# A graph network on one core: edge records padded per node, and dense matrices from two row tiles of TensorE

### Which function is being tuned?

```python
h = relu(layernorm(x)); x = x + segment_sum(edge_weight[:, None] * h[src], dst)          # layer 0
h = relu(layernorm(x)); msg = relu([h[src], h[dst], edge_attr_2] @ mW1 + mb1) @ mW2 + mb2
x = x + update(h, segment_mean(msg, dst))                                                 # layer 1
h = relu(layernorm(x)); x = x + relu(segment_sum(edge_weight[:, None] * (h @ W)[src], dst) + bias)   # layer 2
h = relu(layernorm(x))
for l in range(3):                                                                        # layer 3
    h = gelu(ln(gelu(ln((segment_sum(h[src] + edge_attr_128, dst) + h) @ W1[l].T)) @ W2[l].T) + h)
x = x + h
```

### Which lines change?

The host lays the edges out as records of three words (source, target, weight), padded to whole rows, and hands over the last target of every row of 128 and of every row of 256. The kernel's own copies of sources, targets and weights go. The search compares with 832 ends instead of 1,664 and gathers rows of 256. Each node of a pair has a run of its own, 64 records and one more, which is gathered as whole records; the second run's start follows from the count of the first. The work goes in five chunks of five columns. The attribute gathers and their split move from behind the build into the preparation, the subtraction from GpSimd to VectorE. In the build a node of a pair is told by the half of the partitions that its edges lie on: two products of 64 rows and 49 columns, each in its own row tile of TensorE and its own PSUM bank, stand for one of 128 rows and 98 columns. Weights of a group come first, then the block products, then the counts.

```diff
 WN = 2
-WCOLS = WN * BLOCKS
-QW = 4
-RING = 4
-GROUPS = WPB // QW
 HW = 8
+HCOLS = HW * BLOCKS
 HOTS = WPB // HW
-WPAD = 4 * -(-WCOLS // 4)
+WPAD = 4 * -(-BLOCKS // 4)
+HALF = P // WN
+RUN = HALF + 1
+SUP = 2 * P
+WCH = 5
+WGC = WG // WCH
...
# GpSimd, preparation
-            for g in range(SG):
-                for rows, to in ((src_rows, RS), (dst_rows, RD), (w_rows, RW)):
-                    pool.indirect_dma_start(to[:, g, :], None, rows, ...)
-            pool.wait_ge(tw_ready, 1)
-            for g in range(WG):
-                pool.indirect_dma_start(TD[:, g * P:(g + 1) * P], None, dst_rows, ...)
-            pool.wait_ge(wstart_ready, 1)
-            for g in range(WG):
-                for rows, to, n in ((src_rows, SR, P), (dst_rows, DR, RUN), (w_rows, WR, P)):
-                    pool.indirect_dma_start(to[:, g * n:(g + 1) * n], None, ...)
+            for j in range(WCH):
+                pool.wait_ge(tw_ready, j + 1)
+                for g in chunk_of(j):
+                    pool.indirect_dma_start(TD[:, g * SUP:(g + 1) * SUP].bitcast(I32), None, dst_rows, ...)
+            pool.wait_ge(steps_ready, 1)
+            for g in range(SG):
+                pool.indirect_dma_start(RS[:, g, :, :]..., None, rec.rearrange("t c r -> t (c r)"), ...)
+            for g in range(SG):
+                pool.indirect_dma_start(AT[:, g * 2 * P:(g + 1) * 2 * P], None, attr2.rearrange("e (c a) -> (e c) a", a=1), ...)
+            pool.wait_ge(td_counted, 1)
+            for j in range(WN):
+                for k in range(WCH):
+                    pool.wait_ge(wstart_ready, j * WCH + k + 1)
+                    for g in chunk_of(k):
+                        pool.indirect_dma_start(RB[:, g, j, :, :]..., None, rec.rearrange("t c r -> (t c) r"), ...)
...
# VectorE, preparation: one run of a node
+            for j in range(WN):
+                for k in range(WCH):
+                    dve.wait_ge(chunk_in[k], 16 * WGC * (j + 2))
+                    for g in range(k * WGC, (k + 1) * WGC):
+                        own = RB[:, g, j, :, 1]
+                        last = dve.tensor_scalar(own, own.bitcast(I32), wnode[:, j, g:g + 1], None, ALU.is_equal, ALU.add, accum_out=held[:, j, g:g + 1])
+                    link(last)
+                    if j + 1 < WN:
+                        link(dve.tensor_tensor(chunk(tw, k), chunk(tw, k), chunk(held[:, j, :], k), ALU.add))
+                        dve.tensor_copy(chunk(wstart[:, j + 1, :], k), chunk(tw, k)).then_inc(wstart_ready, 1)
...
# TensorE, the build
             def windows(b, par, products):
-                for q in range(GROUPS):
-                    g, half = q // 2, q % 2
+                def halves(hots, part, pair, w, g, start, stop):
+                    for half in range(WN):
+                        rows = slice(half * HALF, (half + 1) * HALF)
+                        mm = pe.matmul(PP[pair][:, half, w * BLOCKS:(w + 1) * BLOCKS], OA[rows, g % HSLOTS, 0, w, :], hots[rows, g % HSLOTS, part, w, 0:BLOCKS],
+                                       start=start, stop=stop, tile_position=(half * HALF, 0))
+                    return mm
+
+                for g in range(HOTS):
                     pe.wait_ge(hot_ready, (b + 2) * HOTS + g + 1)
-                    pe.wait_ge(count_out, b * GROUPS + q + 1)
-                    pe.wait_ge(group_out, b * GROUPS + q + 1)
-                    for j in range(QW):
-                        w = half * QW + j
-                        one = OA[:, g % HSLOTS, 0, w, :]
-                        pe.matmul(PS[q % 2][:, j * WCOLS:(j + 1) * WCOLS], one, OR[:, g % HSLOTS, 0, w, 0:WCOLS], start=True, stop=True)
+                    pe.wait_ge(group_out, b * HOTS + g + 1)
+                    for w in range(HW):
                         for k in range(PARTS):
-                            mm = pe.matmul(PS[4 + q % 4][:, j * WCOLS:(j + 1) * WCOLS], one, OW[:, g % HSLOTS, k, w, 0:WCOLS],
-                                           start=(k == 0), stop=(k == PARTS - 1))
+                            mm = halves(OW, k, 2 + g % 2, w, g, k == 0, k == PARTS - 1)
                     mm.then_inc(group_ps, 1)
-                    products(q)
+                    products(g)
+                    pe.wait_ge(count_out, b * HOTS + g + 1)
+                    for w in range(HW):
+                        mm = halves(OR, 0, 0, w, g, True, True)
+                    mm.then_inc(count_ps, 1)
...
# ScalarE, the build
-                for q in range(GROUPS):
-                    act.wait_ge(group_ps, b * GROUPS + q + 1 + RING)
-                    for pair, to, done in ((q % 2, CB[par], count_out), (4 + q % 4, WB[par], group_out)):
-                        act.activation(..., PS[pair][:, 0:QW * WCOLS].rearrange("p (w h j) -> p h w j", w=QW, j=WN), ACT.Copy).then_inc(done, 1)
+                def copy_group(to, pair, g, done):
+                    act.activation(..., PP[pair][:, :, 0:HCOLS].rearrange("p j (w h) -> p h w j", w=HW), ACT.Copy).then_inc(done, 1)
+                for g in range(HOTS):
+                    act.wait_ge(group_ps, b * HOTS + g + 1)
+                    copy_group(WB[par], 2 + g % 2, g, group_out)
+                    act.wait_ge(count_ps, b * HOTS + g + 3)
+                    copy_group(CB[par], 0, g, count_out)
```

More of the change, by code:

```diff
@@ L65, with build_gnn @@
 WG = -(-WINDOWS // P)
-QW = 4
-RING = 4
-GROUPS = WPB // QW
 HW = 8
+HCOLS = HW * BLOCKS
 HOTS = WPB // HW
 HSLOTS = 2
-WPAD = 4 * -(-WCOLS // 4)
+WPAD = 4 * -(-BLOCKS // 4)
 BF16 = mybir.dt.bfloat16
 NP = BLOCKS * P
-RUN = P + 1
+HALF = P // WN
+RUN = HALF + 1
+SUP = 2 * P
+SUPS = TROWS * P // SUP
+WCH = 5
+WGC = WG // WCH
 SPECIAL = TROWS
-assert BODIES * U == STEPS and CHUNKS * CHUNK + 1 == BLOCKS and CHUNKS % 2 == 0 and TROWS >= TILES
-def build_gnn(nc, x, src, dst, weight, attr128, attr2, mW1, mb1, mW2, mb2, uW1, ub1, uW2, ub2, gamma, beta,
+assert WCH * WGC == WG and BODIES * U == STEPS and CHUNKS * CHUNK + 1 == BLOCKS and CHUNKS % 2 == 0 and TROWS >= TILES
+def build_gnn(nc, x, rec, dst_rows, ends, sup_ends, attr128, attr2, mW1, mb1, mW2, mb2, uW1, ub1, uW2, ub2, gamma, beta,
               W2g, bias2g, L3W1T, L3b1, L3g1, L3be1, L3W2T, L3b2, L3g2, L3be2, out):
@@ L150, in build_gnn @@
         WW = BIG[:, 2 * NP - WINDOWS:2 * NP]
[L152 to L160, removed]
+        TD = ACCf[:, 0:WG * SUP]
+        RB = ACCf[:, 0:WG * WN * RUN * 3].rearrange("p (g j c r) -> p g j c r", j=WN, c=RUN, r=3)
+        TJ = BIG[:, 0:WGC * SUPS].rearrange("p (k c) -> p k c", c=SUPS)
+        DLBI = BIG[:, WGC * SUPS:(WGC + 1) * SUPS].bitcast(I32)
+        DLB = BIG[:, (WGC + 1) * SUPS:(WGC + 2) * SUPS]
+        LOF = BIG[:, 0:WG * P].rearrange("p (g j c) -> p g j c", j=WN, c=HALF)
+        CODEF = BIG[:, WG * P:2 * WG * P].rearrange("p (g j c) -> p g j c", j=WN, c=HALF)
+        WF = T1f[:, NP - WG * P:NP].rearrange("p (g j c) -> p g j c", j=WN, c=HALF)
         def hots(flat, slots, c):
@@ L221, in build_gnn @@
         w2i = sb("w2i", [P, WG], I32)
-        w2 = sb("w2", [P, WG])
+        wnode = sb("wnode", [P, WN, WG])
         tw = sb("tw", [P, WG])
         twi = sb("twi", [P, WG], I32)
-        wstart = sb("wstart", [P, WG], I32)
+        wstart = sb("wstart", [P, WN, WG], I32)
+        held = sb("held", [P, WN, WG])
         over = sb("over", [P, WG])
@@ L229, in build_gnn @@
         iotab = sb("iotab", [P, P], BF16)
+        iotab1 = sb("iotab1", [P, P], BF16)
         thr = sb("thr", [P, BLOCKS - 1])
@@ L250, in build_gnn @@
         cn = sb("cn", [P, BLOCKS])
[L253 to L256, removed]
+        RS = BIG[:, 2 * NP - SG * 3 * P:2 * NP].rearrange("p (g c r) -> p g c r", c=P, r=3)
+        RELF = BIG[:, 0:SG * P].rearrange("p (g c) -> p g c", c=P)
+        SRCF = BIG[:, SG * P:2 * SG * P].rearrange("p (g c) -> p g c", c=P)
         cmp = T2[:, 2 * SG * P:2 * SG * P + SG * (BLOCKS - 1)].rearrange("p (g b) -> p g b", b=BLOCKS - 1)
-        SRCF = T2[:, SG * P:2 * SG * P].rearrange("p (g c) -> p g c", c=P)
-        PS = [ctx.enter_context(nc.psum_tensor(f"ps{k}", [P, 512], FP32)) for k in range(8)]
+        PP = [ctx.enter_context(nc.psum_tensor(f"ps{k}", [P, 2, 512], FP32)) for k in range(4)]
+        PS = [PP[k // 2][:, k % 2, :] for k in range(8)]
         waits_passed = sem("waits_passed")
@@ L426, in build_gnn @@
         ONE = 2 * F
-        ROWS_PARTS = 13
         WCOPIES = 3 * -(-WG // 4)
@@ L433, in _ @@
         def _(sp):
+            sp.dma_start(DLBI, sup_ends.broadcast_to([P, SUPS])).then_inc(dlb_in, 16)
+            sp.dma_start(dlasti[:, :], ends).then_inc(dlast_in, 16)
             sp.dma_start(X[:, 0:BLOCKS - 1, :], x[0:(BLOCKS - 1) * P, :].rearrange("(b p) f -> p b f", p=P)).then_inc(x_in, 16)
@@ L473, in _ @@
                 sp.dma_start(to, of).then_inc(weights_in, 16)
+            sp.wait_ge(consts, 5)
             sp.dma_start(step_tab[:, 0:AHEAD], iotai[0:2, 0:AHEAD]).then_inc(step_rows_out, 16)
@@ L582, in _, with chunk_of @@
```

(188 more changed lines are left out.)

88 lines of the change are left out of this document (22 added, 66 removed).

### What did one profiled run look like?

One profiled execution on the slowest core, in us unless ns is written; L12 is line 12 of the kernel. 1 busy time (PEld: TensorE's weight loads), 2 busy tenths in 40 slices (PEclk: granted clock), 3 DMA queues, 4 the chain that ended last, 5 costly groups with the idle time before them and its releaser, 6 DMA issues.

```text
span 6167.9 us, 139094 instructions
## 1 busy us (share of the span) xinstructions
PE 5101.8 (83%) x43398; PEld 4289.7 (70%) x43398; DVE 3155.2 (51%) x8955; ACT 1816.0 (29%) x3898; POOL 1965.9 (32%) x2176
## 2 busy tenths in 40 slices
PE   0079999999388888888888888399959998997997
PEld 0079999999377777777777776399946664664664
DVE  4189999998255555555555555500023443433334
ACT  1055555555211111111111112100024444444444
POOL 2621111111377777777777773000000000000000
PEclk8599999999699999999999999699979998998998
DMA  3134444454354555555555552177734434443443
GB/s 68 43 141 204 187 208 198 187 212 196 115 134 131 133 130 133 133 133 133 132 131 133 132 130 67 60 294 292 292 128 166 167 136 148 166 158 126 158 165 125
DMA packets 467318, 944.36 MB, mean 153 GB/s; under 512 B 111429, under 2 KB 398647, under 8 KB 429575
## 3 DMA queue, kind: packets, MB, share of 16 engines
q1 hardware_dynamic: 310295, 753.73, 33.5%
q0 software_dynamic: 58320, 119.99, 8.0%
q10 hardware_dynamic: 98640, 69.90, 4.7%
HBM read 692.71 MB, written 253.12 MB: 153 GB/s over the span
## 4 chain that ended last, share of the span: by engine, by line
PE 64%; POOL 11%; issue 10%; DMA 5%; DVE 4%; ACT 3%; DVEq 2%; ACTq 1%; SPq 0%; POOLq 0%
PE ps L1051 19%; PE ps L918 9%; POOL BIG L674 9%; PE ps L940 9%; PE ps L903 6%; PE ps L1009 4%; PE ps L1019 4%; PE ps L1007 4%; DMA BIG<-table,IDX 4%; PE ps L901 2%; DVEq L366 1%; POOL ACC L597 1%; PE ps L1067 1%; PE ps L1066 1%; PE ps L1081 1%
## 5 line engine op out<-in xcount | busy, mean ns | idle before, releaser
L674 POOL DMA_INDIRECT BIG<-table,IDX x1664 | 1614.9, 970 | 586.3 <-issue 541.0
L1351 DVE TENSOR_TENSOR ACC<-ACC,ps 128x257 f32 x1664 | 702.6, 422 | 569.0 <-PE ps L1019 547.0
L1007 PE MATMUL ps<-T,BIG 128*128 x3328 | 704.3, 295 | 335.4 <-DMA BIG<-table,IDX 193.9
L1007 PEld LDWEIGHTS ps<-T,BIG 128*128 128x128 f32 x3328 | 550.3, 203 | 440.0 <-issue 429.9
L1019 PE MATMUL ps<-BIG 128*128 128x257 f32 x3328 | 813.5, 387 | 0.0
L1009 PE MATMUL ps<-BIG,ident 128*128 128x128 f32 x3328 | 782.6, 319 | 0.0
L1051 PE MATMUL ps<-BIG 128*128 128x384 bf16 x3675 | 616.8, 329 | 131.1 <-DVE BIG L1290 131.1
L918 PE MATMUL ps<-H,ACC 128*128 128x128 f32 x4802 | 690.6, 284 | 0.0
L1019 PEld LDWEIGHTS ps<-BIG 128*128 128x128 f32 x3328 | 619.9, 197 | 75.1 <-DVE ACC L1351 0.3
L903 PE MATMUL ps<-T,BIG 128*128 128x98 bf16 x9408 | 632.8, 206 | 0.0
L1259 DVE TENSOR_TENSOR T<-BIG 128x800 bf16<-128x800 bf16 x1176 | 628.1, 588 | 0.0
(11 more groups left out here) (201 smaller groups left out, 5805.5 us busy)
## 6 DMA issues: line engine op xcount, KB each, us to landing
weight_mat<-ACC SPq DMA_DIRECT2D x49, 3136.0 KB, 9.3
BIG<-weight_mat SPq DMA_DIRECT2D x49, 3136.0 KB, 10.2
BIG<-count_mat SPq DMA_DIRECT2D x75, 1568.0 KB, 6.6
REL_WT<-count_mat SPq DMA_DIRECT2D x72, 1568.0 KB, 6.4
BIG<-in_edge_attr SPq DMA_DIRECT2D x1664, 64.0 KB
count_mat<-BIG SPq DMA_DIRECT2D x49, 1568.0 KB, 12.8
BIG<-rel_tab ACTq DMA_DIRECT2D x416, 128.0 KB
BIG<-table,IDX POOLq DMA_INDIRECT x1664
```

Of the source, the lines that this page charges most:

```text
L674: pool.indirect_dma_start(G[:, q * QUAD + u, :], None, tables[1], bass.IndirectOffsetOnAxis(ap=IDX[:, q, u:u + 1], axis=0)).then_inc(gathe ...
L1007: pe.matmul(to, DT[:, q % 2, u * P:(u + 1) * P], T1[:, b[q * QUAD + u], :], start=True, stop=False)
L1351: dve.tensor_tensor(to, to, PS[4 + u][:, 0:2 * F + 1], ALU.add).then_inc(slots_free, 1)
```

### What were the times without the change?

| | before |
|---|---|
| time, median of 3 runs | 6167.52 us (6166.14 to 6169.82) |
| the profiled execution: its time, its span | 6169.7 us, 6167.9 us |
| busy over the span: PE, DVE, ACT, POOL | 83%, 51%, 29%, 32% |
| busy within 500 to 900 us (the build): PE, DVE, ACT, POOL | 380.83, 366.62, 232.06, 64.12 us of 400 |
| granted TensorE clock within 500 to 900 us | 1.00 |
| within 100 to 200 us (the preparation): PE, DVE, ACT, POOL | 0.00, 61.94, 0.00, 27.29 us of 100 |

### Faster or slower?

New time over old: 1.0074, so slower.

The changed kernel takes 6213.22 us (median of 8 runs, 6209.34 to 6220.16) against 6167.89 us for the kernel before, run beside it: a ratio of 1.0074, interval 1.0063 to 1.0085. It is 45 us slower, where 5860 us was forecast.

What follows compares the result with a forecast made beforehand. TensorE was taken to bound the build, with VectorE and ScalarE staying below it. 6167 - 137 (build) - 135 (preparation) - 35 (attribute gathers behind the build) gave about 5860 us, range 5730 to 6050 us.

Steps and rivals of the forecast that it cites:

- Products of 49 columns in two row tiles: In the build: a pair takes 33 ns where one product of 98 columns took 43.8 ns.
- The sum: Whole kernel: 6167 us less 137 for the build, 135 for the preparation and 35 for attribute gathers, about 5860 us.
- the gain of a group: In the build: eight windows and seven block products get 0.35 us shorter, 137 us over 392 groups.
- The strongest way to the other side: In the build: 49 columns cost as much as 98, adding 549 us, about 6545 us; slower had chance 0.10.
- The preparation: Before the build: fewer gathers, shorter comparisons and overlapping chunks bring the first one-hot near 200 us, 135 us earlier.
- The attribute split out of the path: Behind the build: attribute gathers, their split and store leave the path, counted as 35 us.

Runs made afterwards that it cites:

- the short loop: Changed kernel with TensorE's build loop holding one block per pass instead of two, block products reading H on both sides: 5812.4 us, 0.9416 of the kernel before.

### Why was the prediction wrong?

**The main cause.** TensorE's loop over two blocks grew from 1,416 to 2,440 matmul and weight-load records per pass (per block 512 products and 98 fp32 records, each with its load, against 256 and 98). The pass no longer stays on the chip: 5.06 MB went over the instruction queue instead of 0.44, some 12 packets in each of 24 passes, and TensorE stood still for 325 us in the build. With one block per pass and the same number of products of the same shapes, the queue moved 0.46 MB, the standstill fell to 27 us, and the kernel took 5812 us; with two blocks and the same operands it took 6209 us. These 396 us are the loss, and they turn 6 per cent faster into 0.7 per cent slower.

**Products of 49 columns in two row tiles: right.** I took 33 ns for a pair where one product of 98 columns took 43.8, the middle between one after the other and fully side by side. Measured, 64 products of a group take 0.92 us, so 28.7 ns a pair. The build without the repeated fetches (one block per pass) is 1043 us against 1196 before: 153 us, where 137 were forecast. The Trainium skill, "TensorEngine Tiling (Array Packing)", section Key Properties, says that tiles load weights and multiply in parallel; this trace agrees, with 28.7 ns against 43.8. The same section of the Trainium skill says that a change of tiling drains the array. Here the 14 fp32 records between two tiled stretches take 1.76 us, and the 6 and 8 of the kernel before 0.74 and 0.96 us, 1.70 together, so 0.06 us a group is what shows there of the changes; what of the 0.92 us of the tiled products belongs to them was not measured apart.

**A group's time read as the build's time: the step that failed.** The sum multiplied the gain of a group, 0.35 us, by 392 and took 137 us off the build; the build became 251 us longer. It held that nothing but TensorE's own products could become the limit; VectorE and ScalarE were weighed, and they did stay below. The doubled instructions entered only as a reason for 33 ns; bringing them to TensorE was put at nothing. The group came out as forecast (2.68 to 2.76 us against 2.74); the time between groups did not, with 325 us of standstill and slower products behind it.

**The strongest way to the other side: wrong mechanism.** It was put on the price of a product, 1.40 us a group and 549 us in all, for 6545 us. The product became cheaper; the loss came from instruction fetches, which the prediction does not name.

**The preparation: right in its direction, undersized, and only in part for the reasons given.** The first product starts at 167.67 us instead of 338.70, 171 us earlier, where 135 were forecast. The forecast priced 48 us of gathers and the half of 25 comparisons of 1.97 us. The largest part has no price in it: the search starts at 5.20 us instead of 102.89, 98 us earlier, since the row ends now come with the inputs and it stands first in VectorE's program. From there to the last gather of records it takes 144 us instead of 186, 42 us less, and from that gather to the first product 18 us instead of 50, 31 us less.

**The attribute split out of the path: right.** From the build's last product to the reciprocal of the next statistics it is 16.5 us instead of 51.3, 35 us as forecast. With the preparation's 171 us, the 153 us of the build in the short loop and 2 us of the rest, the change without the repeated fetches is worth 361 us, where the sum had 307.

**What a fetch costs depends on what else moves.** In the two-block loop the standstills fell where the block stores of 4.7 MB filled the DMA engines (share 0.89 to 1.02). In 23 us of a pass in which the share was 0.22, four instruction packets moved and none of TensorE's waits was put down to issue. With the stores cut into seven pieces over the pass, the code was fetched just as often and the kernel took 6010 us: 203 us of the 401 came back. The other 198 us are still lost. At each turn of the pass two standstills are left: one of 1.3 to 1.9 us, where a piece of a store still fills the DMA engines (share 0.84 to 0.98 at the four turns read), and one of 1.6 to 2.5 us with them all but empty (0.00 to 0.02). So a pass that has to be fetched again also costs something at its turn without a store; what holds TensorE in this second standstill stays open.

**The clock takes its part.** The stretch from 500 to 900 us had a granted clock of 1.00 before, 0.87 after, 0.92 with the stores spread, and 1.00 with one block per pass. A run of 14 fp32 records takes 1.76 us at the higher level (2.4 GHz) and 3.28 us behind a standstill, where the clock stood at 0.50 (1.2 GHz). The build lost 404 us against the one-block loop. TensorE's busy time for the same 29,890 product records grew from 979 to 1088 us, so 109 us of the loss are slower products; the other 295 us are idle time.

### What carries over to other kernels?

When a change multiplies the instructions in a loop, compare the megabytes of the instruction queue before and after: growth with the number of passes means that the loop is fetched again. Halving the pass gave back 401 us here, more than all that the change had saved (361 us). Where the loop can't be shortened, keep large stores from filling the DMA engines while it runs: the instruction packets go through the same 16 engines, and cutting each store of 4.7 MB into seven pieces gave back 203 us here.

### What did the runs show of the hardware that was not expected?

- A loop of TensorE with 1,416 or 1,220 matmul and load records per pass was not fetched again in each pass (0.44 and 0.46 MB in the whole run); with 2,440 and 2,832 it was fetched in every pass, about 0.19 MB and 0.22 MB each. Where between 1,416 and 2,440 the change lies was not tried.
- The packets of that queue are about 16 KB (4.60 MB in 281 packets more), and passes in which some 12 of them move lost 16.7 us of 59 (401 us over 24) when they met the block stores, and about 8 us (198 us over 24) when those were spread. Four of them in 23 us with a DMA share of 0.22 cost no standstill.
- Two products of 64 rows and 49 columns in two row tiles follow each other at 14.4 ns a product. The Trainium skill, "TensorEngine Tiling (Array Packing)", section Instruction Overhead, gives about 60 cycles for each matmul, 25 ns at 2.4 GHz as an estimate from it; the trace shows a pair in 28.7 ns, so the two tiles' products overlap and, with two row tiles, the figure is not what each product adds.
